# Two Mamba layers and a mixture of experts on one core: expert rows stored weighted, and the final sum made by gathers that add into x1

**Profiler page.** The page is one execution under the profiler, slowest core; times in us unless marked ns, Lnnn a source line. Parts: engine busy times, 40 slices in busy tenths (PEclk is TensorE's granted clock), DMA queues, the critical chain, the costliest instruction groups (busy, mean ns, idle before and its releaser), DMA issues.

```text
span 1689.7 us, 39852 instructions
## 1 busy us (share of the span) xinstructions
PE 1363.8 (81%) x13198; PEld 1050.0 (62%) x13199; DVE 1126.9 (67%) x2525; ACT 715.1 (42%) x1610; POOL 771.7 (46%) x667
## 2 busy tenths in 40 slices
PE   2788888888888787887786199999999999993940
PEld 1455555555555454454454189999999999972940
DVE  4888888888886878868776645555555555541545
ACT  3655445555552442443432044444444444430433
POOL 1254555555553455545556442523236050537434
PEclk9999999999997898778887599999999999995975
DMA  4212233232222132023032233313032130042024
GB/s 134 100 64 94 94 112 112 87 112 100 78 99 75 34 117 95 30 90 105 26 123 79 83 132 107 99 36 107 31 103 72 67 104 33 31 142 88 31 75 146
DMA packets 91846, 145.64 MB, mean 86 GB/s; under 512 B 13504, under 2 KB 73664, under 8 KB 91648
## 3 DMA queue, kind: packets, MB, share of 16 engines
q1 hardware_dynamic: 79776, 98.38, 17.8%
q0 software_dynamic: 12000, 46.41, 8.4%
HBM read 103.07 MB, written 41.68 MB: 86 GB/s over the span
## 4 chain that ended last, share of the span: by engine, by line
PE 54%; DVE 18%; issue 14%; POOL 8%; ACT 2%; DMA 1%; SPq 1%; DVEq 1%; POOLq 0%; ACTq 0%
PE pe L819 12%; PE pa L819 11%; PE py L831 11%; DVE arena L1179 4%; PE pa L606 4%; PE py L695 3%; DVE arena L1216 3%; PE pm L726 3%; PE pa L598 2%; POOL arena L1770 2%; PE pt L797 1%; POOL arena L1760 1%; DVE arena L1224 1%; PE pz L701 1%; PE pa L630 1%
## 5 line engine op out<-in xcount | busy, mean ns | idle before, releaser
L819 PE MATMUL pe<-arena 128*128 128x128 f16 x3456 | 221.6, 220 | 33.3 <-issue 33.3
L819 PEld LDWEIGHTS pe<-arena 128*128 128x128 f16 x3456 | 201.8, 98 | 43.2 <-issue 42.5
L819 PE MATMUL pa<-arena 128*128 128x128 f16 x3456 | 217.8, 220 | 0.0
L831 PE MATMUL py<-arena 128*128 x1728 | 203.3, 273 | 6.4 <-issue 3.6
L1066 ACT ACTIVATE arena<-pe,arena 128x128 f32<-128x128 f32 x576 | 164.3, 372 | 91.9 <-PE pe L819 90.1
L819 PEld LDWEIGHTS pa<-arena 128*128 128x128 f16 x3456 | 200.4, 98 | 0.0
L1179 DVE SCALAR_TENSOR_TENSOR arena<-pa,arena 128x511 f32<-128x511 f32 (+2 forms) x240 | 178.2, 746 | 11.6 <-ACT arena L882 5.7
L831 PEld LDWEIGHTS py<-arena 128*128 128x128 f16 x1728 | 165.8, 98 | 27.8 <-issue 9.8
L1770 POOL TENSOR_TENSOR arena<-arena 128x512 f32<-128x512 f32 x64 | 81.3, 1270 | 200.7 <-DVE arena L1243 200.5
L1554 DVE SCALAR_TENSOR_TENSOR pm<-pa,arena 128x128 f32<-128x128 f32 x288 | 81.7, 352 | 122.8 <-ACT arena L1066 120.4
L726 PE MATMUL pm<-arena 128*128 128x256 f16 x768 | 114.5, 308 | 45.9 <-DVE arena L1152 45.9
(11 more groups left out here) (214 smaller groups left out, 2451.5 us busy)
## 6 DMA issues: line engine op xcount, KB each, us to landing
arena<-step_rows SPq DMA_DIRECT2D x64, 512.0 KB, 4.3
arena<-in_w_exp POOLq DMA_DIRECT2D x32, 768.0 KB, 4.6
arena<-queue SPq DMA_DIRECT2D x75, 128.0 KB, 2.0
answer<-arena SPq DMA_DIRECT2D x72, 128.0 KB, 1.7
arena<-in_x SPq DMA_DIRECT2D x16, 512.0 KB, 5.6
answer<-zeros SPq DMA_DIRECT2D x10, 512.0 KB, 4.7
arena<-h SPq DMA_DIRECT2D x9, 512.0 KB, 5.4
h<-arena SPq DMA_DIRECT2D x8, 512.0 KB, 2.9
```

Of the source, the lines that this page charges most:

```text
L819: ins = pe.matmul(bank[:, f * P:(f + 1) * P], w_split[:, p, hl, d * 2 * FF + col:d * 2 * FF + col + P], x[:, r, d, :], start=(n == 0), sto ...
L831: ins = pe.matmul(py[:, 0:D], a[:, b, f, :], part(p, hl, W1N + f * D, D), start=(half == 0 and n == 0), stop=(half == 1 and n == len(passe ...
```

**Timings so far.**

| what | value |
|---|---|
| median of three runs | 1693.91 us (1687.83 to 1694.41) |
| profiled execution, its own time | 1691.74 us |
| its span | 1689.7 us |
| TensorE matmul busy | 1363.8 us (81%) |
| VectorE, ScalarE, GpSimd busy | 1126.9 us (67%), 715.1 us (42%), 771.7 us (46%) |
| transposes of one tile to those of the next, in the chain of waits | 1588.56 and 1596.76 us: 8.2 us apart |
| x1 loads issued by GpSimd | 1503.35 to 1509.59 us |
| low gathers issued | from 1509.90, the last one at 1549.01 us |
| matmuls one after the other without a gap until | 1513.24 us |
| second large GpSimd operation | from 1565.83, 14.69 us long |
| last tile's result on VectorE | 1626.50 us |
| high gathers issued | from 1629.76, the last one at 1675.12 us |
| last normalisation on ScalarE | from 1683.97, 2.08 us long |

**Reference program.**

```python
def _L0_ffn_ref(x, gate_w, gate_b, w1, b1, w2, b2):
    gate_logits = jnp.einsum('bsd,de->bse', x, gate_w) + gate_b
    weights, indices = jax.lax.top_k(gate_logits, TOP_K)
    weights = jax.nn.softmax(weights, axis=-1)
    h = jnp.einsum('bsd,edh->ebsh', x, w1) + b1[:, None, None, :]
    xh, gh = jnp.split(h, 2, axis=-1)
    act = jax.nn.silu(gh) * xh
    out_e = jnp.einsum('ebsf,efd->ebsd', act, w2) + b2[:, None, None, :]
    out_e = jnp.transpose(out_e, (1, 2, 0, 3))
    sel = jnp.take_along_axis(out_e, indices[..., None], axis=2)
    return jnp.sum(sel * weights[..., None], axis=2)
x = L0_attn_x
x = _layernorm(x + _L0_attn_ref(x, ...), axis=-1)        # x1
x = _layernorm(x + _L0_ffn_ref(x, ...), axis=-1)
```

**Modification.** The softmax weight of a token is computed where it is routed. The queue rows are three numbers longer: the weight of the higher-numbered expert (`W_OTHER`), what the lower-numbered one has more than that (`W_MORE`), both with the scale of the matmuls in them, and the lower-numbered expert (`E_MIN`). Per tile VectorE compares that number with the tile's expert (`weigh_rows`) to get each row's weight, ScalarE makes a weighted bias row, and the result is stored already weighted. Once the weights of the last expert are split, x1 is loaded into `total`; when experts 0 to 6 are stored, 32 gathers add (`compute_op=ALU.add`) the low rows into `total` by DMA. The high rows are added by gathers too, batch by batch, each batch waiting for those tiles of expert 7 that hold its tokens (`need_i`, worked out in the plan). The last layer norm is taken in place on `total`, with one semaphore per batch.

```diff
 QROWS = NTOK + P
 DUMMY = NE * QROWS
+QW = D + 3
+W_OTHER, W_MORE, E_MIN = D, D + 1, D + 2
 WB = 3
...
-    queue = nc.dram_tensor("queue", [DUMMY + 4 * P, D], F32, kind="Internal").ap()
+    queue = nc.dram_tensor("queue", [DUMMY + 4 * P, QW], F32, kind="Internal").ap()
     step_rows = nc.dram_tensor("step_rows", [2, NK * NH, P], F32, kind="Internal").ap()
...
@@ -534,7 +535,7 @@
             sp.dma_start(b2a, b2.unsqueeze(0).to_broadcast([P, NE, D])).then_inc(bias_in, 16)
             with sp.Fori(0, NJ // WB) as i:
                 for r in range(WB):
-                    sp.wait_ge(f_t_full, WB * i + (r + 1))
+                    sp.wait_ge(w_ready, WB * i + (r + 1))
                     sp.sem_inc(hop, 1)
...
-            with sp.Fori(0, NB // 2) as i:
-                for q in range(2):
-                    store_out(i, q)
-            for q in range(2):
-                sp.wait_ge(out_done[q], 16 * (NB // 2))
+            for b in range(NB):
+                sp.wait_ge(f_out, b + 1)
+                sp.dma_start(out[b * T:(b + 1) * T, :].rearrange("(k p) d -> p k d", p=P),
...
@@ -1079,10 +1074,14 @@
                 high_part(i, r, 0)
                 gate(i, r, 1, ex_)
                 high_part(i, r, 1)
+                e.wait_ge(w_ready, WB * i + (r + 1))
+                e.sem_inc(hop, 1)
+                e.activation(b_row[:, r], b2a[:, bass.ds(ex_, 1), :].rearrange("p o d -> p (o d)"), ACT.Copy,
+                             scale=w_row[:, r:r + 1]).then_inc(b_ready, 1)
 
             e.wait_ge(plan_done, 1)
             rows_out(0, 0)
-            e.wait_ge(bias_in, 32)
+            e.wait_ge(bias_ready, 1)
             for r in range(WB):
...
-            normalise(0, True)
-            with e.Fori(1, NB // 2) as i:
-                normalise(i, False)
+            def root(b):
+                e.wait_ge(f_var, b + 1)
+                e.activation(fsd[:, b], fve[:, b], ACT.Sqrt).then_inc(f_rs, 1)
+
+            def normalise(b):
+                e.wait_ge(f_scale, b + 1)
+                for k in range(LG):
+                    row = total[:, b * LG + k]
+                    ins = e.activation(row, row, ACT.Identity, scale=frs[:, b, k:k + 1], bias=fnb[:, b, k:k + 1])
+                ins.then_inc(f_out, 1)
+
+            root(0)
+            for b in range(1, NB):
+                root(b)
+                normalise(b - 1)
+            normalise(NB - 1)
...
@@ -1297,6 +1296,10 @@
                 dve.tensor_tensor(oh1, iota, top_f[:, :, 0].unsqueeze(2).to_broadcast([P, NK, NE]), ALU.is_equal)
                 ch.link(dve.tensor_tensor(oh2, iota, top_f[:, :, 1].unsqueeze(2).to_broadcast([P, NK, NE]), ALU.is_equal))
                 dve.tensor_tensor(oh, oh1, oh2, ALU.add).then_inc(oh_ready, 1)
+                wq = 1 - st.q
+                dve.tensor_tensor(x1b[:, wq, :, E_MIN], top_f[:, :, 0], top_f[:, :, 1], ALU.min)
+                ch.link(dve.tensor_tensor(e_gt, top_f[:, :, 0], top_f[:, :, 1], ALU.is_gt))
+                ch.link(dve.tensor_scalar(sgn, e_gt, 2.0 / (S1 * S2), -1.0 / (S1 * S2), ALU.mult, ALU.add))
 
             def s3_place(st, ch):
 
...
-                dve.tensor_scalar(pw[:, :, 0], p2, -0.5, 0.5, ALU.mult, ALU.add)
+                dve.tensor_tensor(x1b[:, wq, :, W_MORE], p2, sgn, ALU.mult)
                 ch.link(dve.tensor_tensor(pick[:, 1], pos, oh2, ALU.mult))
-                dve.tensor_scalar(pw[:, :, 1], p2, 0.5, 0.5, ALU.mult, ALU.add)
-                dve.tensor_reduce(pw[:, :, 2], pick[:, 0], AX.X, ALU.add)
-                ch.link(dve.tensor_reduce(pw[:, :, 3], pick[:, 1], AX.X, ALU.add))
+                dve.tensor_scalar(x1b[:, wq, :, W_OTHER], x1b[:, wq, :, W_MORE], -0.5, 0.5 / (S1 * S2), ALU.mult, ALU.add)
+                dve.tensor_reduce(pw[:, :, 0], pick[:, 0], AX.X, ALU.add)
+                ch.link(dve.tensor_reduce(pw[:, :, 1], pick[:, 1], AX.X, ALU.add))
...
-            dve.tensor_tensor(swap, row1, row2, ALU.is_gt)
-            dve.tensor_tensor(keep, row2, row1, ALU.is_gt)
             dve.tensor_tensor(rows_lh[:, 0], row1, row2, ALU.min)
             step(dve.tensor_tensor(rows_lh[:, 1], row1, row2, ALU.max))
-            dve.tensor_copy(slot_low, rows_lh[:, 0]).then_inc(low_rows, 1)
-            for s, (first, second) in enumerate(((keep, swap), (swap, keep))):
-                dve.tensor_tensor(w_part, first, route[:, :, 0], ALU.mult)
-                step(dve.tensor_tensor(w_lh[:, :, s], second, route[:, :, 1], ALU.mult))
-                step(dve.tensor_tensor(w_lh[:, :, s], w_lh[:, :, s], w_part, ALU.add))
-            dve.sem_inc(low_rows, 1)
+            dve.tensor_copy(slot_lh, rows_lh).then_inc(slots_ready, 1)
+
+            step(dve.tensor_scalar(n7[0:1], last_count[0:1, :], qbase[0:1, NE - 1:NE], None, ALU.subtract))
+            step(dve.tensor_tensor(cmp7[0:1], n7[0:1].unsqueeze(2).to_broadcast([1, NB, NTILE]),
+                                   j128[0:1].unsqueeze(1).to_broadcast([1, NB, NTILE]), ALU.is_gt))
+            step(dve.tensor_reduce(t7[0:1], cmp7[0:1], AX.X, ALU.add))
+            step(dve.tensor_scalar(t7[0:1], t7[0:1], end[0:1, NE - 2:NE - 1], None, ALU.add))
+            step(dve.tensor_tensor(cmpj[0:1], jrow[0:1, 0:NJ].unsqueeze(1).to_broadcast([1, NB, NJ]),
+                                   t7[0:1].unsqueeze(2).to_broadcast([1, NB, NJ]), ALU.is_lt))
+            for s in range(WB):
+                ins = dve.tensor_reduce(need_f[0:1].rearrange("p (b s) -> p b s", s=WB)[:, :, s],
+                                        cmpj[0:1].rearrange("p b (g s) -> p s b g", s=WB)[:, s], AX.X, ALU.add)
+            step(ins)
+            dve.tensor_copy(need_i[0:1], need_f[0:1]).then_inc(need_ready, 1)
 
 
             dve.sem_inc(o_ready, 1)
...
@@ -1542,6 +1554,17 @@
                 dve.wait_ge(xh_ready, WB * i + (r + 1))
                 dve.tensor_tensor(xl[:, r % WB].rearrange("p d t -> p (d t)"), pt[:, 0:KD * P],
                                   xh[:, r % WB].rearrange("p d t -> p (d t)"), ALU.subtract).then_inc(x_done, 1)
+
+            def weigh_rows(i, r):
+
+                j, b = WB * i + r, r % WB
+                dve.wait_ge(xq_in[b], 16 * (i + (r // WB + 1)))
+                dve.sem_inc(hop, 1)
+                dve.scalar_tensor_tensor(w_eq[:, b:b + 1], xq[:, b, E_MIN:E_MIN + 1], e_tab[:, bass.ds(j, 1)],
+                                         xq[:, b, W_MORE:W_MORE + 1], ALU.is_equal, ALU.mult).then_inc(w_half, 1)
+                dve.wait_ge(w_half, j + 1)
+                dve.tensor_tensor(w_row[:, b:b + 1], w_eq[:, b:b + 1], xq[:, b, W_OTHER:W_OTHER + 1],
+                                  ALU.add).then_inc(w_ready, 1)
 
             def gated(i, r, half, ex_):
 
@@ -1567,22 +1590,25 @@
                 ex_ = dve.value_load(plan_i[0:1, bass.ds(WB * i + (r + NJT), 1)], min_val=0, max_val=NE - 1)
                 for half in range(2):
                     gated(i, r, half, ex_)
+                    if half == 0:
+                        weigh_rows(i, r + 1)
                     low_part(i, r, half)
 
             def result(i, r, first):
 
                 b = r % WB
-                ex_ = dve.value_load(plan_i[0:1, bass.ds(WB * i + (r + NJT), 1)], min_val=0, max_val=NE - 1)
+                dve.wait_ge(b_ready, WB * i + (r + 1))
                 dve.wait_ge(o_full, WB * i + (r + 1))
                 if not first:
                     dve.wait_ge(ans_out[b], 16 * i)
                 dve.sem_inc(hop, 1)
-                dve.scalar_tensor_tensor(yt[:, b], py[:, 0:D], 1.0 / (S1 * S2),
-                                         b2a[:, bass.ds(ex_, 1), :].rearrange("p o d -> p (o d)"),
+                dve.scalar_tensor_tensor(yt[:, b], py[:, 0:D], w_row[:, b:b + 1], b_row[:, b],
                                          ALU.mult, ALU.add).then_inc(o_ready, 1)
 
             rows_low(0, 0)
+            weigh_rows(0, 0)
             dve.wait_ge(bias_in, 32)
+            dve.tensor_scalar(b2a, b2a, S1 * S2, None, ALU.mult)
             dve.tensor_scalar(b1v, b1a[:, :, 0:NF], S1, None, ALU.mult).then_inc(bias_ready, 1)
             dve.wait_ge(bias_ready, 1)
             for r in range(WB):
...
@@ -1601,47 +1627,35 @@
             result(NJ // WB - 1, WB - 1, False)
 
 
-            def slots(i, q):
-
-                dve.tensor_copy(slot_c[:, q], rows_lh[:, 1, bass.ds(LG * (2 * i + q), LG)]).then_inc(idx_ready, 1)
-
-            def finish(i, q, ahead):
-                ch = Chain(dve, c_fin, 4, 2 * i + q)
-                ch.link(dve.tensor_copy(wv[:, q], w_lh[:, bass.ds(LG * (2 * i + q), LG), :]))
-                dve.wait_ge(got[q], 16 * LG * (i + 1))
-                dve.sem_inc(hop, 1)
-                if ahead:
-                    slots(i + 1, q)
+            fin_steps = [0]
+
+            def fin_step(ins):
+
+                fin_steps[0] += 1
+                ins.then_inc(c_fin, 1)
+                dve.wait_ge(c_fin, fin_steps[0])
+
+            def spread_of(b):
+                dve.wait_ge(got[b], 16 * LG)
```

(203 more changed lines are left out.)

2 lines of the change are left out of this document (removed).

**Forecast.** TensorE was taken to bound the expert phase, with high gathers and VectorE filling the 63 us after the last tile. The terms gave 1693.9 - 34 - 6 + 15 + 3 + 3 = about 1674 us, range 1648 to 1704.

**Effect.** Run time went down by 2.9%.

The kernel after the change takes 1641.34 us (median; 1635.14 to 1644.70) beside 1690.47 us of the kernel before on the same chip: the ratio is 0.9705 (95% interval 0.9686 to 0.9723), some 49 us faster. The profiled execution spans 1644.6 us where before had 1689.7, so the two traces differ by 45.1 us; the profiled execution of the kernel after, 1646.42 us, was 5 us above its median.

What follows compares the result with a forecast made beforehand.

Steps and rivals of the forecast that it cites:

- The stall under the low gathers stays, less 6 us for the x1 loads: TensorE under the 32 low gathers: 9.79 us of work in 42 us remains; x1 loads no longer beside them save 6 us.
- 15 us for high gathers under expert 7: Expert 7's matmuls: 32 more gathers, in bursts of 5 us with pauses, cost TensorE 15 us, up to 40 us possible.
- The rival on record: All 64 gathers stall TensorE, 40 us for the high ones, 12 us for slower issue: about 1708 us; slower outcome's chance 0.18.
- 34 us less at the end: After the last tile: early high gathers and less VectorE work leave about 29 us where the trace has 63.
- 3 us for the adding inside the gather: In the gathers: adding, which has no price in the trace, was given a cost of 3 us.
- 3 us for the small work per tile and in the plan: Per tile and in the plan: weights, bias row and b2 scaling cost 3 us, VectorE and ScalarE being about half idle.
- the +9 us allowed for it: Stretch with gathers under the matmuls: 15 us cost for the high gathers, less 6 us credited to the x1 loads.

**Why the prediction was wrong.**

The main cause of the gain is that TensorE no longer stands still while the low gathers are issued, and that is so because they are issued more slowly. In the kernel before, 32 copying gathers 1.25 us apart left TensorE 9.79 us of work in 42 us. The kernel after has 32 adding gathers 1.85 us apart and 41.40 us of work in 42; from the tile result stored just around their start to the last one it needs 79.9 us instead of 119.3. That is 39.5 of the 45.1 us between the traces. With the gathers of the kernel before left as they were and only spaced to 1.61 us by a small GpSimd operation, the time fell from 1689 to 1658 us; at 1.83 us TensorE worked 39.16 of 42 us and those ten tiles took 82.3 us, so the pace by itself gave 37 of the 39.5 us. With the low gathers of the kernel after made to copy, which also made them 1.25 us apart again, the stall was back (120.0 us) and the time was 1661.8 us. Adding gathers at 1.25 us were not run. What TensorE lacks while it stands still is open.

- **The stall under the low gathers stays, less 6 us for the x1 loads.** This is the step that failed. The prediction read that TensorE did 9.79 us of work in 42 and took that for a fixed price of the gathers, so it carried the stall over. It was a price of the pace, and the stall went: the ten tiles took 79.9 us instead of 119.3. The 6 us credited to the missing x1 loads were wrong too: without these loads the kernel before took 1688.7 us, as with them (1689.2), and stalled alike.
- **15 us for high gathers under expert 7.** They cost nothing measurable: with all high gathers after the last tile the same ten tiles took 79.7 us, with them underneath 79.9 us. The rival on record, that all 64 gathers would stall TensorE, had slower issue down as a further cost, where slower issue is what removes the stall. The 15 us rested in part on TensorE keeping its pace for 2.6 us after the first low gather; the rows give 3.3 us, from 1509.90 to 1513.24.
- **34 us less at the end.** The mechanism was half right and the size wrong: the end fell from 62.5 to 49.5 us, by 13.1. The prediction took the eight batches on VectorE, 2.9 us each, to set it; where their rows had landed they took 1.9 to 2.3 us. The gathers set it, since an adding one keeps GpSimd 1.55 us where a copying one takes 0.95; when the last tile was stored, 19 of the 32 high gathers were still to be issued, 35.0 us, and 14.5 us followed. Starting them early was worth 25 us of the end: with all of them after the last tile 60.0 us passed from there to the last gather instead of 35.0, and the kernel took 1660.0 us. Against that stands the slower issue, an estimated 12 us: in that run 57.5 us passed from the first to the last high gather, where the kernel before had 45.4.
- **3 us for the adding inside the gather.** The trace had no price, and it was 0.60 us per gather, 38 us of GpSimd's time for 64. By the same estimate it cost about 12 us at the end, and the slower pace that came with it gave back some 37 to 39.5 us under the matmuls. That was nobody's intention: the gain from it is luck.
- **3 us for the small work per tile and in the plan.** Rather too much. Up to the 62nd tile 4.0 us were added, but one tile near the x1 loads, now under the matmuls of the expert phase, took 12.23 us instead of about 8.2 and accounts for them. With the x1 loads moved behind these tiles the same stretch took 514.6 us, against 514.9 in the kernel before: the small work per tile cost nothing that can be measured. The 3.5 us until the first tile lie within what one and the same program scatters (986 to 996 us).

By terms, the sum was -34 - 6 + 15 + 3 + 3 = -19 us (from 1693.9 that gives 1674.9, not 1674); measured between the traces is -13.1 - 39.5 + 4.0 + 3.5 = -45.1 us. Two large misses partly cancelled: the stretch with the gathers under the matmuls came out 48.5 us better than the +9 us allowed for it, the end 20.9 us worse. That the kernel would be faster was right, but mostly for a reason that the prediction did not have.

**What to carry to other kernels.**

When an engine idles for "issue" while GpSimd issues gathers back to back, test the pace before counting gathers: one small operation between them costs a few lines, and here, put into the kernel before and nothing else changed, it gained 31 us. Price a DMA that computes by its issue on GpSimd (0.60 us more per 128 rows here), and look whether GpSimd then sets the end. Curing one stall can put work that nobody waited for on the path: when the gathers were spaced out further, to 1.83 us, TensorE gained 7 us more, but the two large GpSimd sums then ended after the last tile and took them back.

**What the runs showed of the hardware that was not expected.**

- Copying gathers of 128 rows of 1 KB, back to back at 1.25 us, starved TensorE: 6.3 to 10.0 us of work in 42 us in three kernels. In the kernel before, TensorE ran on for 3.3 us after the first gather, and it still went by single matmuls about 2 us apart at 1554.2, 5 us after the last one was issued at 1549.01. At 1.61 us it did 35.6, at 1.83 us 39.2; adding gathers at 1.85 us left it 41.3 to 41.4. The slight difference between the last two wasn't followed up. The DMA engines weren't full: their share in these stretches was 0.32 to 0.46, and 0.60 without it in the kernel after. The Trainium skill, "SBUF — State Buffer", section "Who interferes with whom", states that DMA never contends with a compute engine; the trace doesn't show where the engines met, but matmuls did stand still under a stream of gathers, so for TensorE's time the measurement decides.
- VectorE may be touched as well. In the kernel before, with copying gathers in flight at the end, one of the eight batches has gaps of 1.53 and 1.63 us between its operations, the second of them with nothing shown that it waited for:

```profile
1649.90 1.41 DVE L1622 BATCH_NORM_STATS2 arena<-arena 128x6 f32<-128x256 f32 x4 [0.23 <-issue]
1652.84 0.38 DVE L1626 BATCH_NORM_AGGREGATE arena<-arena 128x2 f32<-128x6 f32 x4 [1.53 <-DVE arena L1622]
1654.85 0.17 DVE L1628 TENSOR_SCALAR arena<-arena 128x4 f32<-128x4 f32 x1 [1.63 <-issue]
```

The other seven batches, most of them under the same gathers, don't have such gaps, so it isn't shown that the gathers cause them.

- What it is that TensorE lacks in the stall stays open. The Trainium skill, "Runtime: NRT & Kernel Launch", section "Instruction fetch mechanics", states that each sequencer fetches its instructions by a DMA queue of its own. Late instructions would fit an engine that idles for "issue", but the traces don't bear it out: the profile of the kernel before lists 70 packets on queues called "instruction" in the whole span, and none between 1500 and 1560 us; the kernel after and its variant with copying gathers have none there either. Whether these records hold every fetch isn't shown, so this stays a guess.
